# Order of the second query tile's maxima and of the attention's residual in a fused cross-attention kernel

### What is the reference?

```python
qn = layer_norm(Q, ln_q_g, ln_q_b)
q, k, v = heads(qn @ Wq + bq), heads(KV @ Wk + bk), heads(KV @ Wv + bv)
attn = softmax(einsum('bhqd,bhkd->bhqk', q, k) / sqrt(16))
x = Q + (einsum('bhqk,bhkd->bhqd', attn, v) @ Wo + bo)
h = layer_norm(x, ln_ff_g, ln_ff_b)
x = x + silu(h @ W1 + b1) @ W2 + b2
# second layer: linear attention with the same ctx as key and value
Q_phi, K_phi = elu(x), elu(ctx)
KV = einsum('bnd,bne->bde', K_phi, ctx)
Z = 1 / (einsum('bnd,bd->bn', Q_phi, K_phi.sum(1)) + 1e-6)
out = layer_norm(x + einsum('bnd,bde->bne', Q_phi, KV) * Z, gamma, beta)
```

### Which lines change?

On VectorE the two maxima of the second query tile come ahead of batch b's residual and statistics. The low part of the transposed maxima comes directly behind the statistics, ahead of the mean and variance. On TensorE the transposes of the maxima stand between the two halves of the last `up` block; before, they stood behind the first `down` block. The transposed scores of head pair p go to bank (p + 2) mod 4 of S, and the waits for the low part of the maxima and for the low part of hT move from pair 0 to pair 2.

```diff
--- before.py
+++ after.py
@@ -543,13 +543,14 @@
             def scores_T(a, b, p):
                 if p == 0:
                     pe.wait_ge(max_stacked, 16 * 2 * done(a))
+                if p == 2:
                     pe.wait_ge(maxT_split, done(a))
                     if b is not None:
                         pe.wait_ge(hT_split, done(b))
                 if p >= 4:
                     pe.wait_ge(probs_set, done(a, PAIRS, p - 3))
                 for ab in range(2):
-                    last = nc.tensor.matmul(S[0:LK, p % 4, ab * LQ:(ab + 1) * LQ], k_stack[0:100, ab, p],
+                    last = nc.tensor.matmul(S[0:LK, (p + 2) % 4, ab * LQ:(ab + 1) * LQ], k_stack[0:100, ab, p],
                                             q_stack[0:100, a.slot, p], start=True, stop=True)
                 last.then_inc(st_ps, 1)
 
@@ -633,12 +634,13 @@
                 up(2)
                 if f is not None and not is_first(f):
                     x_columns(f)
+                up(3, [0])
+                if a is not None:
+                    max_columns(a)
+                up(3, [1])
                 if a is not None and is_first(a):
                     spread_bo(f, 1)
-                up(3)
                 down(0)
-                if a is not None:
-                    max_columns(a)
                 if f is not None:
                     if is_first(f):
                         pe.wait_ge(wq_split, 1)
@@ -832,7 +834,7 @@
                     wait(act, pv_ps, 2 * number(a))
                     for p in range(PAIRS):
                         act.wait_ge(st_ps, done(a, PAIRS, p + 1))
-                        nc.scalar.activation(probs[:, 2 * p:2 * p + 2], S[0:LK, p % 4].rearrange("k (h q) -> k h q", h=2),
+                        nc.scalar.activation(probs[:, 2 * p:2 * p + 2], S[0:LK, (p + 2) % 4].rearrange("k (h q) -> k h q", h=2),
                                              ACT.Exp).then_inc(probs_set, 1)
 
 
@@ -1100,6 +1102,9 @@
                     last.then_inc(k_split, 1)
                     if is_first(f):
                         spread_dense()
+                if a is not None:
+                    maxima(a, 1, 0)
+                    maxima(a, 1, 1)
                 if b is not None:
                     dve.wait_ge(wo_ps, done(b))
                     dve.wait_ge(x_bo_set, done(b))
@@ -1108,20 +1113,16 @@
                     V.tensor_tensor(x1[:], bank(0), x_bo[:], ALU.add).then_inc(x1_set, 1)
                     dve.wait_ge(x1_set, done(b))
                     row_stats(1, x1, stat2)
+                if a is not None:
+                    dve.wait_ge(maxT_hid, done(a))
+                    wait(dve, max_stacked, 16 * 2 * number(a))
+                    lo_part(maxT_lo[:], S[0:H, 0, 0:LQ], maxT_hi[:]).then_inc(maxT_split, 1)
                 if b is not None:
                     mean_variance(1, stat2, mv2, b)
-                if a is not None:
-                    maxima(a, 1, 0)
-                if a is not None:
-                    maxima(a, 1, 1)
                 if f is not None and not is_first(f):
                     x_low()
                 if d is not None and not is_last(d):
                     hidden(d, 2)
-                if a is not None:
-                    dve.wait_ge(maxT_hid, done(a))
-                    wait(dve, max_stacked, 16 * 2 * number(a))
-                    lo_part(maxT_lo[:], S[0:H, 0, 0:LQ], maxT_hi[:]).then_inc(maxT_split, 1)
                 if a is not None and is_first(a):
                     dense_rows()
                     w1_low()
```

### What did one profiled run look like?

One profiled execution on the slowest core, in us unless ns is written; L12 is line 12 of the kernel. 1 busy time (PEld: TensorE's weight loads), 2 busy tenths in 40 slices (PEclk: granted clock), 3 DMA queues, 4 the chain that ended last, 5 costly groups with the idle time before them and its releaser, 6 DMA issues.

```text
span 926.0 us, 21786 instructions
## 1 busy us (share of the span) xinstructions
PE 892.5 (96%) x7640; PEld 818.4 (88%) x7640; DVE 671.4 (73%) x1543; ACT 578.1 (62%) x1259; POOL 560.6 (61%) x911
## 2 busy tenths in 40 slices
PE   6879999999999999999999999999999999999996
PEld 3558999999999999999999999999999999998885
DVE  4666777777777777777777777777777777777755
ACT  3546667666666766666676666666666666666542
POOL 5234356765665676565567656566765656676556
PEclk9789999999999999999999999999999999999998
DMA  7333344442344444234444423444442244443000
GB/s 212 62 61 58 57 81 80 76 63 59 59 68 81 81 76 64 59 57 69 80 81 76 66 59 56 69 80 82 75 67 60 55 69 80 81 76 52 15 13 34
DMA packets 56675, 63.69 MB, mean 69 GB/s; under 512 B 8051, under 2 KB 44021, under 8 KB 56566
## 3 DMA queue, kind: packets, MB, share of 16 engines
q1 hardware_dynamic: 56134, 61.51, 37.8%
q10 hardware_dynamic: 432, 0.79, 0.6%
HBM read 15.87 MB, written 8.39 MB: 26 GB/s over the span
## 4 chain that ended last, share of the span: by engine, by line
PE 91%; DVE 4%; DMA 2%; ACT 1%; issue 1%; SPq 1%; POOL 1%; POOLq 0%; DVEq 0%; ACTq 0%
PE X L536 19%; PE X L442 18%; PE X L328 17%; PE S L552 6%; PE S L458 6%; PE X L568 6%; PE X L366 5%; PE S L328 5%; PE S L404 3%; PE S L366 2%; PE X L382 1%; DMA k_stack<-k_hi 1%; PE S L491 1%; PE X L478 1%; DVE neg_max L944 1%
## 5 line engine op out<-in xcount | busy, mean ns | idle before, releaser
L1247 POOL TENSOR_TENSOR a_lo<-act_f,a_hi 128x512 fp32r<-128x512 f32 x128 | 163.8, 1292 | 177.5 <-ACT a_hi L699 177.5
L835 ACT ACTIVATE probs_all<-S 120x512 f32<-120x512 f32 x256 | 135.2, 602 | 30.6 <-PE S L552 30.6
L442 PE MATMUL X<-hT_lo,w_hi 128*128 128x256 f32 x512 | 148.2, 290 | 0.0
L705 ACT ACTIVATE late<-X 128x512 f32<-128x512 f32 x128 | 75.8, 592 | 112.7 <-PE X L442 112.7
L536 PE MATMUL X<-w_lo,a_hi 128*128 128x256 f32 x512 | 145.3, 284 | 0.0
L442 PE MATMUL X<-hT_hi,w_lo 128*128 128x256 f32 x512 | 143.0, 279 | 0.0
L442 PE MATMUL X<-hT_hi,w_hi 128*128 128x256 f32 x512 | 142.8, 279 | 0.0
L536 PE MATMUL X<-w_hi,a_hi 128*128 128x256 f32 x512 | 142.4, 278 | 0.0
L536 PE MATMUL X<-w_hi,a_lo 128*128 128x256 f32 x512 | 142.4, 278 | 0.0
L944 DVE TENSOR_REDUCE neg_max<-S 128x8 f32<-128x960 f32 x128 | 141.0, 1144 | 0.2 <-PE S L458 0.2
L952 DVE SCALAR_TENSOR_TENSOR act_f<-late,X 128x512 f32<-128x512 f32 x128 | 86.9, 679 | 36.4 <-ACT late L705 36.2
(11 more groups left out here) (169 smaller groups left out, 2415.1 us busy)
## 6 DMA issues: line engine op xcount, KB each, us to landing
q_stack<-q_hi SPq DMA_DIRECT2D x62, 256.0 KB, 5.6
xs<-in_x_dram SPq DMA_DIRECT2D x32, 256.0 KB, 2.7
q_stack<-q_lo SPq DMA_DIRECT2D x31, 256.0 KB, 7.0
out_dram<-x_tiles SPq DMA_DIRECT2D x31, 256.0 KB, 2.1
k_stack<-k_hi SPq DMA_DIRECT2D x128, 60.0 KB, 4.2
cs<-in_ctx_dram SPq DMA_DIRECT2D x32, 120.0 KB, 2.1
k_stack<-k_lo SPq DMA_DIRECT2D x64, 60.0 KB, 4.0
act_f<-in_L_xattn_W_dram SPq DMA_DIRECT2D x1, 1024.0 KB, 7.7
```

Of the source, the lines that this page charges most:

```text
L442: last = nc.tensor.matmul(o, (w1_hi, w1_lo)[s][:, c, m * P:(m + 1) * P], (hT_hi, hT_lo)[v][:, c], start=(n == 0), stop=(n == len(parts) - 1))
L705: nc.scalar.activation(th[:, u % 2], X[:, 2 + u % 2], ACT.Tanh, scale=0.5).then_inc(th_set, 1)
L835: nc.scalar.activation(probs[:, 2 * p:2 * p + 2], S[0:LK, p % 4].rearrange("k (h q) -> k h q", h=2), ACT.Exp).then_inc(probs_set, 1)
L1247: G.tensor_tensor(a_lo[:, u], act_f[:, u], a_hi[:, u].bitcast(F32), ALU.subtract).then_inc(a_split, 1)
```

### What were the times without the change?

| | before |
|---|---|
| time, median of 3 (lowest to highest) | 928.52 us (928.42 to 929.69) |
| the profiled execution's own time | 927.86 us |
| span of that execution in the profile | 926.0 us |
| granted TensorE clock, mean | 0.984 |
| PE busy | 892.5 us, 96% |
| DVE busy | 671.4 us, 73% |
| ACT busy | 578.1 us, 62% |
| POOL busy | 560.6 us, 61% |
| chain that ended last: share of PE | 91% |

### What happened to the run time?

Slower: a run takes 3.1% more time than it did.

| | before | after |
|---|---|---|
| time, median | 928.47 us (927.41 to 929.69) | 957.1 us (956.53 to 958.39) |
| ratio to before, 95% interval | | 1.0309 (1.0293 to 1.0326) |
| span of the profiled execution | 926.0 us | 955.4 us |
| granted TensorE clock, mean | 0.984 | 0.990 |
| PE busy | 892.5 us, 96% | 897.3 us, 94% |

The change makes the kernel 3.1% slower. The page of the changed kernel: the busy times of the engines, and the chain that ended last, by engine.

The account below looks back on a forecast made before the run. TensorE, busy 96% of the span, was taken to bound the kernel. About 30 batches times 0.92 us is 27.6 us, so 928.5 becomes 956; 955 us was predicted, range 944 to 962, slower 0.88.

Parts of the forecast that it names:

- TensorE bounds the kernel, and work that only moves can gain little: Whole kernel: TensorE is busy 96% of the span, 27 us per batch; the change adds and removes no work.
- The mean and variance end 2.2 us later: VectorE, second layer norm: behind the two maxima (2.11 us), mean and variance end near 464.4 instead of 462.19.
- 1.28 us of ScalarE's slack swallows part of it: ScalarE, before the normalised rows: the shift ended at 464.01, the rows began at 465.29; this slack absorbs 1.28 us.
- 0.92 us lost in each batch, 30 batches, 27.6 us: TensorE, transposes of the normalised rows: 2.2 less 1.28 us shows as waiting in each of about 30 batches.
- The down block still gets its residual in time: TensorE, down block: its residual comes at about 463.15, before the block's turn near 463.4, so no loss there.
- The low part of x: Low part of x: it moves by less than 0.1 us and lies inside TensorE's wait for the rows.
- The strongest way to the other side: Slack absorbs the delay or the mean comes forward; earlier transposes remove small low-part waits: about 926 us; faster 0.06.

### Why the prediction held

The main cause of the loss: VectorE takes the second tile's two maxima (2.1 us) ahead of the attention's residual, so the mean, variance, shift and normalised rows of the second layer norm come late, and TensorE, which nothing held up for long in the middle of a batch before, waits for those rows in every batch. Its weight loads wait for them 31.0 us over the execution, against 2.7 before, and the time went from 928.5 to 957.1 us. With this one move alone in the kernel before, it took 956.55 us, 1.0312 times the kernel before (1.0289 to 1.0334), and 0.93 us more in each batch, of the 1.02 us that the whole change costs.

- TensorE bounds the kernel, and work that only moves can gain little: this held. With the change whole but for the path from the late mean to TensorE (the rows made with constants, and GpSimd's low part of the second activation block ahead of the shift), the kernel took 927.67 us beside 927.63 before, and a batch 27.05 us beside 26.98. The maxima's transposes come 2.0 us earlier and their low part 1.6, and bring nothing: for the low part of the maxima, the weight loads of the transposed scores had waited once before, 1.2 us.
- The mean and variance end 2.2 us later: this held. Counted from the transposes of the attention's output (454.80 before, 467.84 after), they were forecast at about 9.6 and ended at 9.59 us; before, at 7.39. With the maxima's low part taken out from between the statistics and the mean, that end came only 0.07 us earlier, a batch took 0.09 us less, and the kernel still took 957.91 us. So it is the maxima that make nearly all of the delay.
- 1.28 us of ScalarE's slack swallows part of it: this held. ScalarE stood idle 2.88 us for the shift in the batch read, and started the rows 0.03 us behind its end.
- 0.92 us lost in each batch, 30 batches, 27.6 us: the term was a little small. A batch grew from 26.98 to 28.00 us, by 1.02, and the wait came in 31 batches. The transposes of the rows started 12.61 us behind those of the attention's output, where the sum said 12.55: it left out the hand-off from the shift to ScalarE, 0.03 us; the shift ended 1.84 instead of 1.82 us behind the mean, and TensorE began 0.06 instead of 0.05 us behind the rows. The rest of the batch grew by 0.04. The sum said 956 and 955 was given; 957.1 was measured.
- The down block still gets its residual in time: this held; the residual ended at 476.18 and the down block began at 476.57 us in the batch read. The low part of x, forecast less than 0.1 us later, ended 0.08 later.

What the prediction didn't see is a second way by which the late mean holds TensorE. GpSimd's program makes the low part of the second activation block behind the shift. With the rows made from constants alone, the kernel still took 952.82 us, and TensorE's weight loads waited 22.0 us for that low part. Only with both ways cut did the loss go. The Trainium skill (Perfetto Trace Analysis, Optimization Strategy) advises to find the gaps of the engine that limits, and the semaphore and the instruction that end them. This trace agrees for the first gap, 31 waits on the rows, and the run with constants shows that behind the instruction so found stands a second one of nearly the same lateness.

The strongest way to the other side, earlier transposes taking out small waits, was there in part: weight-load waits on the low part of x fell from 8.2 to 3.4 us, but those on the maxima rose from 2.7 to 6.8, and both come ahead of the wait for the rows, which sets the time.

Not tried: the rest of the change without its move of the two maxima; and the whole change with a later turn of TensorE for the rows' transposes and for the low part of the activation.

### What carries over to other kernels?

Before an instruction is put ahead of others on an engine with idle time, follow what it pushes back, through every engine, to the turn of the limiting engine, and compare the delay with the slack at the tightest hand-off: here 2.2 us of delay met 1.28 us of slack, and about the difference was paid in nearly each of the 32 batches. An earlier operand is worth only the wait that its reader had. And count all ways out of a late result, those through another engine's program order too: when the first wait is taken away, the next one stands behind it.

### What did the runs show of the hardware?

An instruction of VectorE that was put between two that depend on each other was nearly free: with the low part of the maxima (0.39 us busy) between statistics and mean, the mean started 0.99 us behind the statistics' start; without it, 0.90 us, 0.15 us of that idle. The Trainium skill (VectorE: DVE Perf Modes, The DRAIN you can't avoid) reports that a semaphore behind each copy of a chain cost nothing extra. This trace differs a little: the low part of the maxima, which doesn't depend on the statistics, started 0.08 us before their end. The statistics, which wait for the residual, started 0.03 us behind its end, and the mean, whose wait is followed by one more semaphore instruction, 0.15 us behind the statistics' end in the kernel before. What the semaphores alone cost isn't separated.

TensorE's idle time of 0.7 to 1.0 us in each batch didn't lower its granted clock: between 88 and 872 us of the changed kernel it was 1.00 of full speed, as between 88 and 844 us of the kernel before. The means of the whole executions (0.990 and 0.984) hold the start and the end as well.
